# Layers 1 and 2 of a four-layer cross-attention chain, ordered by batch element

### What does this kernel compute?

```python
# layer 1: one head of width 128, normalisation after each residual sum
y = layer_norm(y + attention(y, y, WQ1, WK1, WV1, causal=True), g1, be1)
y = layer_norm(y + attention(y, ctx, WQ2, WK2, WV2, causal=False), g2, be2)
y = layer_norm(y + relu(y @ W_ff1 + b_ff1) @ W_ff2 + b_ff2, g3, be3)
# layer 2: 16 heads of width 8, normalisation ahead, rotary q and k
h = ln(x); x = x + attn(rope(q(h)), rope(k(h)), v(h), causal=True) @ sa_wo + sa_bo
h = ln(x); x = x + attn(rope(q(h)), rope(k(ctx)), v(ctx)) @ ca_wo + ca_bo
h = ln(x); x = x + gelu(h @ fc1_w + fc1_b) @ fc2_w + fc2_b
```

### What was edited?

The arithmetic stays; the order does, by batch element, what it did by stage. In layer 1, the first batch element's way to the cross attention lies between the second one's self-attention tiles, and its cross-attention tiles come before the second one's way; in the same manner for the feed-forward. In layer 2, the first batch element's projection, normalisation and queries are put into the loop over the second one's head groups (at blocks 19, 20, 24, 27 and 28 of 32, all in PSUM bank 7); the row maxima of the cross attention are taken for two bands of heads at a time instead of four (16 reductions instead of 8); maxima, shifts, scores, outputs and turns of both batch elements follow one list on each engine, and the feed-forward blocks of the first batch element begin before the second one's output projection.

```diff
+FIRST_STATE_AT, FIRST_PROJECTED_AT, FIRST_TURNED_AT, FIRST_QUERIES_AT, FIRST_SWAPPED_AT = 19, 20, 24, 27, 28
...
+MAX_SLOT = (1, 2, 0, 1, 2, 0, 1, 2) + (2, 0, 0, 1, 2, 0, 1, 2)
+SCORE_SLOT = (2, 0, 1, 2, 0, 1, 1, 2) + (2, 0, 1, 2, 0, 1, 2, 0)
...
+HIDDEN_1, OUTPUTS_1 = (2, 3, 4, 5), 6
+HIDDEN_2, OUTPUTS_2 = (2, 3, 0, 1), 4
...
+                            m = n // 2
+                            if m == FIRST_PROJECTED_AT + 1:
+                                rstds_of("L2.ln2", 0)
+                            if m == FIRST_TURNED_AT + 1:
+                                add_bias("L2.co", "L2.ln2.xh", 0, 1)
...
+            if stop >= 2:
+                diagonals()
+                rstds_of("L2.ln2", 1)
+                add_bias("L2.co", "L2.ln2.xh", 1, B)
+                if stop >= 3:
+                    pool.wait_ge(S("heads.pv"), count("L2.sa", "pv") + 4 * T)
+                    pool.memset(v_band[:, :, :, :, :], 0.0).then_inc(S("L3.v.base"), 1)
+                for h in range(B):
+                    rstds_of("L2.ln3", h)
+                    add_bias("L2.ff", "L2.ln3.xh", h, h + 1)
+            if stop >= 3:
...
+                def queries(k):
+                    pe.wait_ge(S("state.T"), state("L1.ca", k))
+                    project("L1.ca", W["L1_xattn_WQ2"], k, k).then_inc(S("L1.ca.q.mm"), 1)
...
+                def steps(i):
+                    scores(i)
+                    if i == 1:
+                        put_rows(0)
+                    if i == 3:
+                        put_rows(1)
+                    turn(i - 1)
+                    if i % T >= 2:
                         outputs(i - 2)
...
+            def second_queries(k):
+                pe.wait_ge(S("state.T"), state("L2.ca", k))
+                project("L2.ca", W["L2_xattn_ca_wq"], k, 7).then_inc(S("L2.ca.q.mm"), 1)
+            def second_swapped(k):
+                pe.wait_ge(S("L2.ca.qraw"), k + 1)
+                pe.matmul(ps[:, 7, :], swap[:, :], half(qT, k), start=True, stop=True).then_inc(S("L2.ca.swapped"), 1)
...
+                last = B * V * QB
                 for m in range(last + PV_BEHIND):
                     if m < last:
                         scores(m)
                     if m >= PV_BEHIND:
                         outputs(m - PV_BEHIND)
-                        if (m - PV_BEHIND) % blocks == 0 and m > PV_BEHIND:
-                            turn((m - PV_BEHIND) // blocks - 1)
-                turn(B * V - 1)
+                        g = (m - PV_BEHIND) // QB - 1
+                        if (m - PV_BEHIND) % QB == 0 and g >= 0:
+                            if g >= 1:
+                                pe.wait_ge(S("heads.out"), count("L2.sa", "out") + g)
+                            if g == V:
+                                pe.wait_ge(S("add.x"), count("L2.ca0", "x") + 1)
+                            if g == V + 1:
+                                pe.wait_ge(S("state.T"), state("L2.ca", 0))
+                            if g == V + 2:
+                                pe.wait_ge(S("L2.ca.q"), 1)
+                            head_turn("L2.sa", g)
+                    if m == FIRST_STATE_AT:
+                        turn_half(xh, "L2.sa.out", 0, V, bank=7)
+                    if m == FIRST_PROJECTED_AT:
+                        project_half("L2.ca0", W["L2_xattn_sa_wo"], 0, 7)
+                    if m == FIRST_TURNED_AT:
+                        pe.wait_ge(S("heads.out"), count("L2.sa", "out") + V + 1)
+                        turn_half(xh, "L2.ln2.xh", 0, bank=7)
+                    if m == FIRST_QUERIES_AT:
+                        pe.wait_ge(S("heads.out"), count("L2.sa", "out") + V + 2)
+                        second_queries(0)
+                    if m == FIRST_SWAPPED_AT:
+                        second_swapped(0)
+                    if m >= last - 1:
+                        between(m - last + 1)
+                pe.wait_ge(S("heads.out"), count("L2.sa", "out") + B * V - 1)
+                head_turn("L2.sa", B * V - 1)
...
+                def maxima(i):
+                    at = i // 2 * P
+                    for j in range(2):
+                        band = 2 * (i % 2) + j
+                        r = slice(BAND * band, BAND * (band + 1))
+                        mm = pe.matmul(ps[:, 2 * MAX_SLOT[i] + j, 0:V * M], qT[r, at:at + P], km2[r, i // (2 * QB), :, :],
+                                       start=True, stop=True)
+                    mm.then_inc(S("heads.sc"), 1)
...
+                def first_maxima(part):
+                    if part == 0:
+                        pe.wait_ge(S("ctx.masked"), 2 * V + B)
+                        pe.wait_ge(S("L2.ca.q"), 1)
+                    if part < 2:
+                        pe.wait_ge(S("heads.e"), count("L2.sa", "e") + 62 + part)
+                        maxima(part)
+                    if part == 1:
+                        pe.wait_ge(S("heads.e"), count("L2.sa", "e") + 64)
+                        maxima(2)
+                    if part == 2:
+                        after("max", 1)
+                        maxima(3)
+                def rest():
+                    after("max", 2)
+                    maxima(4)
+                    turn_half(xh, "L2.sa.out", 1, V, bank=7)
+                    after("max", 3)
+                    maxima(5)
+                    project_half("L2.ca0", W["L2_xattn_sa_wo"], 1, 7)
+                    after("max", 4)
+                    maxima(6)
+                    after("max", 5)
+                    maxima(7)
+                    shifts(0)
+                    scores(0)
+                    after("qs", 2)
+                    scores(1)
+                    turn_half(xh, "L2.ln2.xh", 1, bank=7)
+                    after("qs", V)
+                    scores(2)
+                    second_queries(1)
+                    after("e", 1)
+                    scores(3)
+                    outputs(0)
+                    second_swapped(1)
+                    after("e", 2)
+                    scores(4)
+                    after("e", 3)
+                    scores(5)
+                    outputs(1)
+                    pe.wait_ge(S("L2.ca.q"), B)
+                    turn(0)
...
+                    after("out", 3)
+                    turn(3)
+                    after("max", 12)
+                    maxima(14)
+                    after("max", 13)
+                    maxima(15)
+                    turn_half(xh, "L2.ca.out", 0, V, bank=7)
+                    shifts(1)
+                    scores(8)
+                    after("qs", V + 2)
+                    scores(9)
+                    project_half("L2.co", W["L2_xattn_ca_wo"], 0, 7)
+                    after("qs", 2 * V)
+                    scores(10)
+                    after("e", 9)
+                    scores(11)
+                    outputs(4)
+                    after("e", 10)
...
+                    outputs(7)
+                    pe.wait_ge(S("state.T"), state("L2.ff", 0))
+                    turn(5)
+                    after("out", V + 2)
+                    turn(6)
+                def last_turn():
+                    after("out", V + 3)
+                    turn(7)
+                def second_outputs():
+                    turn_half(xh, "L2.ca.out", 1, V, bank=7)
+                    project_half("L2.co", W["L2_xattn_ca_wo"], 1, 6)
...
+                single_head()
+                pe.wait_ge(S("ffw.loaded"), 96)
+                hidden_blocks("L1.ff", l1_w1, HIDDEN_1, range(FC))
+                pe.wait_ge(S("one.x"), 2 * T)
+                out_rows("L1.ff", l1_w2, 0, OUTPUTS_1)
+                turn_half(xh, "L1.ln2.xh", 1)
+                hidden_blocks("L1.ff", l1_w1, HIDDEN_1, range(FC, B * FC))
+                out_rows("L1.ff", l1_w2, 1, OUTPUTS_1)
...
+                first_maxima, rest, last_turn, second_outputs = cross_heads()
+                self_heads(first_maxima)
+                rest()
+                pe.wait_ge(S("heads.e"), count("L2.ca", "e") + 2 * B * V)
+                hidden_blocks("L2.ff", l2_w1, HIDDEN_2, range(2))
+                last_turn()
+                hidden_blocks("L2.ff", l2_w1, HIDDEN_2, range(2, FC))
+                second_outputs()
+                out_rows("L2.ff", l2_w2, 0, OUTPUTS_2)
+                turn_half(xh, "L2.ln3.xh", 1, bank=7)
+                hidden_blocks("L2.ff", l2_w1, HIDDEN_2, range(FC, B * FC))
+                out_rows("L2.ff", l2_w2, 1, OUTPUTS_2)
...
+                    if n == 2 * FIRST_STATE_AT + 1:
+                        state_out("L2.ca0", halves=[0], bank=7)
+                    if n == 2 * FIRST_TURNED_AT + 1:
+                        second_state(0)
+                    if n == 2 * FIRST_QUERIES_AT + 1:
+                        second_raw(0)
...
+                    if n == 0:
+                        second_state(1)
+                    if n == 2:
+                        second_raw(1)
+                    if n == 2 * V - 1:
```

(265 more changed lines are left out.)

352 lines of the change are left out of this document (172 added, 180 removed).

### What did one profiled run look like?

How to read it: one execution, slowest core, us unless ns; L and a number is a source line. 1 busy time by engine, 2 the same in 40 slices (tenths; PEclk the granted TensorE clock), 3 DMA queues, 4 the chain that set the end, 5 groups by cost and what they waited for, 6 DMA issues and landing times.

```text
span 576.6 us, 7976 instructions
## 1 busy us (share of the span) xinstructions
PE 410.9 (71%) x2721; PEld 215.6 (37%) x2721; DVE 367.9 (64%) x808; ACT 247.1 (43%) x481; POOL 238.3 (41%) x378
## 2 busy tenths in 40 slices
PE   6769665966888999966897597266666656344497
PEld 3535544633333433333522455022223222222346
DVE  2543656254999511145833516999998898989742
ACT  2003332313100466632073151789997786334341
POOL 4024033255300244434000122599997799236420
PEclk9758965978899999997598689555555555655699
DMA  9300000000000000000000000278886668122401
GB/s 273 117 1 1 3 1 1 1 0 0 1 2 1 1 1 2 1 1 1 0 1 0 2 0 2 41 141 148 147 154 119 115 123 149 37 47 51 86 1 36
DMA packets 88974, 26.08 MB, mean 45 GB/s; under 512 B 81061, under 2 KB 88167, under 8 KB 88935
## 3 DMA queue, kind: packets, MB, share of 16 engines
q1 hardware_dynamic: 88935, 25.58, 22.5%
HBM read 5.61 MB, written 0.52 MB: 11 GB/s over the span
## 4 chain that ended last, share of the span: by engine, by line
PE 40%; DVE 32%; POOL 19%; issue 5%; ACT 2%; DMA 2%; POOLq 0%; DVEq 0%; ACTq 0%
POOL k_stack L554 12%; DVE k_stack L1616 8%; PE ps L785 6%; PE ps L799 5%; POOL stats L545 3%; PE ps L677 3%; PE ps L618 3%; PE ps L689 3%; DVE stats L1710 2%; DVE xh L1291 2%; POOL rstd L467 2%; PE ps L808 2%; PE ps L610 2%; DVE cr_max L1401 2%; DVE cr_sum L1415 2%
## 5 line engine op out<-in xcount | busy, mean ns | idle before, releaser
L1710 DVE TENSOR_REDUCE stats<-ps 128x2 f32<-128x1024 f32 x64 | 77.7, 1214 | 2.4 <-PE ps L1045 2.0
L1148 ACT ACTIVATE e_buf<-ps 128x1024 f32<-128x1024 f32 (+4 forms) x56 | 39.6, 778 | 86.2 <-PE ps L785 86.2
L1247 ACT ACTIVATE e_buf<-ps,stats,sders 128x512 f32<-128x512 f32 x88 | 67.7, 774 | 18.3 <-POOL stats L545 18.3
L1065 PE MATMUL ps<-k_stack,q_stack 128*32 128x128 bf16 x512 | 38.6, 307 | 40.7 <-DVE k_stack L1723 40.6
L554 POOL TENSOR_SCALAR k_stack<-e_buf,stats 128x512 int16<-128x512 f32 x88 | 62.7, 723 | 2.1 <-DVE stats L1717 1.5
L465 POOL TENSOR_SCALAR rstd<-mv 128x4 f32<-128x4 f32 x18 | 4.1, 228 | 140.2 <-DVE mv L1285 137.2
L1065 PEld LDWEIGHTS ps<-k_stack,q_stack 128*32 128x32 bf16 x512 | 22.3, 129 | 70.3 <-DVE k_stack L1723 68.3
L1616 DVE TENSOR_REDUCE k_stack<-ps 128x4 f32<-128x1024 f32 (+3 forms) x32 | 45.0, 1483 | 2.6 <-PE ps L758 2.6
L1045 PE MATMUL ps<-q_stack 32*128 32x512 bf16 x128 | 37.6, 588 | 12.4 <-ACT e_buf L1247 8.9
L413 POOL TENSOR_SCALAR_AFFINE_SELECT e_buf<-e_buf 128x256 f32<-128x256 f32 x44 | 17.6, 407 | 66.1 <-ACT e_buf L1148 65.3
L610 PE MATMUL ps<-ident,xh 128*128 128x128 f32 x80 | 18.9, 383 | 33.6 <-DVE xh L1291 32.6
(11 more groups left out here) (269 smaller groups left out, 881.5 us busy)
## 6 DMA issues: line engine op xcount, KB each, us to landing
wsq<-in_squares SPq DMA_DIRECT2D x3, 384.0 KB, 4.7
k_stack<-k_stack SPq DMA_TRANSPOSE x64, 3.1
spread<-in_spread SPq DMA_DIRECT2D x1, 896.0 KB, 6.7
x<-in_x SPq DMA_DIRECT2D x1, 512.0 KB, 4.2
l_w<-in_L_xattn_W_ff SPq DMA_DIRECT2D x2, 256.0 KB, 7.1
l_w<-in_L_xattn_fc_w SPq DMA_DIRECT2D x2, 256.0 KB, 7.7
l_w<-in_L_xattn_ff_w SPq DMA_DIRECT2D x1, 512.0 KB, 8.7
out<-x SPq DMA_DIRECT2D x2, 256.0 KB, 2.3
```

The source lines that it names most:

```text
L1065: mm = pe.matmul(ps[BAND * band:BAND * (band + 1), 7, qb * P:(qb + 1) * P], v_band[:, kb, b, V * band + v, :], t_keys[n % len(t_keys)][:, ...
L1148: act.activation(e_ring[n % len(e_ring)][0:rows, :, 0:N - kb * P], ps[0:rows, 2 * (n % 3):2 * (n % 3) + 2, 0:N - kb * P], ACT.Exp).then_in ...
L1247: act.activation(e_ring[n % len(e_ring)][:, j, :], ps[:, 2 * (n % 3) + j, :], ACT.Exp, bias=stats[:, 1, c:c + 1], scale=sders[:, 8:9], acc ...
L1710: dve.tensor_reduce(stats[:, 0, c:c + 2], ps[:, 2 * (n % 3):2 * (n % 3) + 2, :], AX, ALU.max, negate=True).then_inc(S("ints.nm"), 1)
```

### How fast was the old version?

| | before |
|---|---|
| device time, median of 3 | 579.68 us (578.42 to 579.95) |
| the profiled execution | 578.32 us, span 576.6 us |
| PE (TensorE matmul) busy | 410.9 us, 71% |
| DVE (VectorE) busy | 367.9 us, 64% |
| ACT (ScalarE) busy | 247.1 us, 43% |
| POOL (GpSimd) busy | 238.3 us, 41% |
| mean granted TensorE clock | 0.748 |

### What was predicted before the run?

No single engine was taken to bound the kernel where the change acts, but the chain through all of them. 579.7 - 12 (layer 1) - 24 (layer 2: 28 saved, 3.5 given back) = 544 us, 8 in 10 between 528 and 560.

### Did it help?

Faster: a run takes 5.3% less time than it did.

| | before | after |
|---|---|---|
| device time, median | 579.71 us (578.42 to 579.95) | 548.53 us (548.17 to 549.63) |
| ratio, 95% interval | | 0.9468 (0.9452 to 0.9485) |
| profiled execution, span | 576.6 us | 546.5 us |
| PE / DVE / ACT / POOL busy | 410.9 / 367.9 / 247.1 / 238.3 us | 397.7 / 367.9 / 247.0 / 239.0 us |
| mean granted TensorE clock | 0.748 | 0.780 |

The account below looks back on a forecast made before the run.

Parts of the forecast that it names:

- Layer 1, forecast 12: Layer 1, self-attention to feed-forward: overlapping the two batch elements' ways with cross-attention tiles saves together 12 us.
- cover the first way (5): Layer 1, self-attention to cross attention: half of the 10.90 us of tiles lies under the second element's way, saving about 5.
- the second way would be nearly hidden (7): Layer 1, cross attention to feed-forward: this 7.60 us way is nearly hidden, saving about 7 us more.
- The head loop, forecast +3.5: Layer 2's head loop: about 3.5 us of the first element's TensorE work moves in, and the loop grows by that much.
- The rival: Layer 2's head loop: five insertions each stall TensorE about 2.5 us (12 us); with merged stretches serial, 592 us; slower 0.05.
- The stretch behind it, forecast 81 to 53: Layer 2, last self-attention group to feed-forward: holes fill and the clock rises, 80.7 to 53 us, 28 saved.
- The direction of the clock: Layer 2, last self-attention group to feed-forward: with fewer holes the granted clock should rise; no size given.

### Why was the prediction right, and which terms were mis-sized?

The forecast was 544 us, as 579.7 - 12 (layer 1) - 28 (layer 2 from the last self-attention group to the feed-forward) + 3.5 (the first batch element's way, put into the loop over the second one's head groups); measured were 548.5 us. Sign, place and mechanism were right. That the sum came so near is in part luck: layer 1 gave 5.8 us less than forecast and the head loop cost 2.0 more, and the stretch behind it gave 3.4 more.

**Main cause.** The changed kernel is faster because one batch element's way through projection, normalisation, transpose and query projection, in which one engine after the other works and the rest wait, now lies under the other element's tiles and groups. The largest single part is layer 2's first way: with it alone taken out of the head loop again and put behind it, the kernel took 566.8 us, 18.3 more than the changed one, of a gain of 31.2. With the feed-forward put behind the second element's way again it took 556.4 us (7.9 more), with layer 1 put back 557.5 us (8.9 more). These three add to 35.1, more than 31.2, so they are not independent parts.

**The clock is a part, not the cause.** In the stretch of layer 2 the granted clock rose from 0.77 to 1.00. With the order of before and matmuls without use in TensorE's idle places, the clock rose to between 0.93 and 1.00 there too, and the kernel took 570.9 us: 8.2 us of the 31.2. The Trainium skill, "TensorE: Matmul & The Clock Gate", Part 1, says that "the default state is throttled, and activity releases the throttle". The traces agree: the maxima and shifts ran at 0.55 before and at 1.00 with the filled places. The 8.2 us are a lower bound, since the matmuls without use stood in the chain of waits for 5.1 us themselves; with these added, an estimate, the clock would be worth about 13 us. What remains for the order is 18 to 23 us. In turn an exposed way also pays for its idle time in clock: with the first way put behind the head loop, TensorE ran at 0.67 over the 40.8 us behind the last group, and the query projection took 2.09 us instead of 1.05. So the 18.3 us of that run hold some of the clock too.

**Layer 1, forecast 12, in the traces 6.2.** The step said that half of the cross-attention tiles would cover the first way (5) and that the second way would be nearly hidden (7). From the second element's self-attention moments to the first feed-forward block the time did fall from 29.4 to 19.1 us, 10.3 less. What the step left out is what was given back: those moments began 2.3 us later, since the first element's normalisation and projection now lie between the last self-attention tiles, and from the feed-forward block to the first causal maximum 1.9 us more passed. Filling TensorE's idle places in layer 1 with matmuls without use changed the time by 0.9 us, inside its uncertainty. That does not clear the clock: in the trace of that run the stretch from those moments to the first causal maximum became 4.7 us shorter, at a mean granted clock of 0.92, and the one ahead of them 4.2 us longer, since the clock had fallen there before the first of the added matmuls; why is open.

**The head loop, forecast +3.5, measured +5.5.** The step said that the first element's work put into the loop over the second one's head groups costs its matmuls, about 3.5 us. Its five pieces took 0.6, 1.1, 0.6, 1.05 and 1.07 us of TensorE, 4.4 in sum, and two pieces of the cross attention's maxima (0.72 and 0.74 us in the chain of waits) now lie ahead of the last group's outputs. TensorE was busy for 62.2 of 62.9 us, as before for 57.1 of 57.3: the loop takes added work at its full price, but the round trips between the pieces left TensorE idle for next to nothing there (0.7 us in the whole loop). The rival, that each of the five insertions would stall the loop for 2.5 us, is refuted.

**The stretch behind it, forecast 81 to 53, measured 81.3 to 46.0.** The direction of the clock was in the forecast, its size not: TensorE's work there, plus the 5.2 us moved ahead, is 45.4 us at 1.00 instead of 59.2 at 0.77, and TensorE was idle for 5.8 us in it instead of 22.2. But the stretch is also shorter because the second element's way now lies in the feed-forward, which the forecast left as it was: from its first block to its second residual sum it went from 16.9 to 20.8 us. In all, the time from the last group to layer 3's first maximum fell from 107.8 to 76.4 us, by 31.4.

In sum: -6.2 + 5.5 - 31.4 = -32.1 us; layers 0 and 3, which the change leaves alone, were 1.9 us longer in the profile of the changed kernel, and its span is 30.1 us shorter.

### What carries over to other kernels?

Where a chain of stages passes through all engines and the batch elements don't meet, give each element its own place in the chain, and put the short engine-to-engine way of one into a loop of the other that is full on one engine: there it costs its matmuls (4.4 us here) and not its round trips (put behind the loop, the same way made the kernel 18.3 us slower here). Count the way's low-clock aftermath into what it costs: a way with idle TensorE made the matmuls behind it slower too. Before such a rewrite, useless matmuls in the idle places show how much of the loss is at least only clock; look in the chain of waits for what they cost themselves (5.1 us here, beside a gain of 8.2).

### What did the runs show of the hardware that was not expected?

Layer 0, with the same instructions in all kernels, ended between 51.8 and 54.3 us in the profiles: its matmuls that pick the ten tokens took 2.0 us in one trace and 3.6 us in another, where the granted clock around them was 0.95 and 0.50, and the load of x landed after 4.2 to 4.9 us. Differences below 2 us between separate sets of runs are therefore not read here.

The clock does not fall at the same place in each execution, even in code that is the same: from 52 to 58 us, at the end of layer 0 and the start of layer 1, TensorE was busy for 5.2 of 6 us both in the changed kernel, run again, and in the one with filled places in layer 1, which begin only at 77.9 us. In the first the granted clock stayed at 1.00 through 60 us, in the second it was 0.90 and then 0.50 from 58 to 60 us.
